# Quantising x in the first FFN: scales a word apart, the scaling product on GpSimd, a third PSUM pair

**Profiler page.** The page is one execution under the profiler, slowest core; times in us unless marked ns, Lnnn a source line. Parts: engine busy times, 40 slices in busy tenths (PEclk is TensorE's granted clock), DMA queues, the critical chain, the costliest instruction groups (busy, mean ns, idle before and its releaser), DMA issues.

```text
span 1584.0 us, 26585 instructions; the slowest of 8 cores (1572.9 to 1584.0 us)
## 1 busy us (share of the span) xinstructions
PE 1368.3 (86%) x8800; PEld 753.6 (48%) x8800; DVE 1118.9 (71%) x1518; ACT 796.8 (50%) x1013; POOL 348.1 (22%) x365
## 2 busy tenths in 40 slices
PE   0455778999996999997999999957999999999996
PEld 0232333555553454455666666633545545455553
DVE  7975774888765999935666777645776776777762
ACT  5683553888753665534555555433434433433431
POOL 5541221655531323301122222110000000000000
PEclk9977998999998999998999999979999999999998
DMA  7459695687852589823233321183001001001000
GB/s 196 152 158 213 150 155 168 189 251 231 279 193 78 163 264 321 274 79 140 91 118 117 149 96 45 51 289 124 27 28 54 28 28 50 31 27 41 28 14 27
DMA packets 53574, 202.50 MB, mean 128 GB/s; under 512 B 6144, under 2 KB 8448, under 8 KB 48448
## 3 DMA queue, kind: packets, MB, share of 16 engines
q1 hardware_dynamic: 52896, 192.15, 36.1%
q0 software_dynamic: 544, 8.65, 4.9%
HBM read 143.89 MB, written 73.92 MB: 138 GB/s over the span
## 4 chain that ended last, share of the span: by engine, by line
PE 63%; DVE 19%; issue 7%; DMA 6%; ACT 3%; DVEq 1%; POOL 1%; SPq 1%; ACTq 0%; POOLq 0%
PE psd L635 10%; PE psg L614 9%; PE psu L614 9%; PE psg L546 6%; PE psP L702 6%; PE psu L546 6%; DMA s_h<-hc 4%; PE psd L570 4%; PE psP L723 4%; DVE bmh L1261 2%; DVE hq L1279 2%; PE psT L520 2%; DVE wbm L1261 2%; PE psT L590 2%; DVE wq L1279 2%
## 5 line engine op out<-in xcount | busy, mean ns | idle before, releaser
L1616 POOL TENSOR_TENSOR wl<-wl,wiv 128x1024 f32<-128x1024 f32 (+1 forms) x68 | 174.5, 2566 | 182.2 <-DVE wiv L1267 182.2
L546 PE MATMUL psg<-Wcg,xqT 128*128 128x512 bf16 (+1 forms) x768 | 183.3, 385 | 31.8 <-DVE hc L1326 29.5
L614 PE MATMUL psg<-Wg,xqT 128*128 128x512 bf16 (+1 forms) x768 | 168.9, 363 | 4.1 <-DVE hA L1429 2.7
L546 PE MATMUL psu<-Wcu,xqT 128*128 128x512 bf16 (+1 forms) x768 | 171.8, 367 | 0.0
L614 PE MATMUL psu<-Wu,xqT 128*128 128x512 bf16 (+1 forms) x768 | 168.4, 362 | 0.0
L570 PE MATMUL psd<-Wd,hqT 128*128 128x512 bf16 x704 | 160.5, 385 | 0.0
L635 PE MATMUL psd<-Wd,hqT 128*128 128x512 bf16 x704 | 156.9, 383 | 1.4 <-ACT hqT L1087 1.4
L546 PEld LDWEIGHTS psg<-Wcg,xqT 128*128 128x128 bf16 x768 | 75.8, 103 | 106.8 <-issue 48.4
L520 PE MATMUL psT<-ident,wq 128*128 128x128 bf16 x528 | 47.6, 242 | 88.6 <-DVE wq L1279 62.3
L1326 DVE TENSOR_TENSOR hc<-sg,psu 128x512 f32<-128x512 f32 x96 | 60.2, 636 | 80.6 <-PE psu L546 34.0
L546 PEld LDWEIGHTS psu<-Wcu,xqT 128*128 128x128 bf16 x768 | 76.8, 100 | 82.1 <-issue 8.5
(11 more groups left out here) (138 smaller groups left out, 2556.9 us busy)
## 6 DMA issues: line engine op xcount, KB each, us to landing
hin<-s_h SPq DMA_DIRECT2D x16, 1408.0 KB, 9.0
s_h<-hc SPq DMA_DIRECT2D x80, 256.0 KB, 4.8
xin<-x SPq DMA_DIRECT2D x32, 512.0 KB, 8.1
wl<-wgate SPq DMA_DIRECT2D x22, 512.0 KB, 4.4
wl<-wup SPq DMA_DIRECT2D x22, 512.0 KB, 4.4
wl<-wdown SPq DMA_DIRECT2D x16, 512.0 KB, 4.9
s_x<-xin SPq DMA_DIRECT2D x16, 512.0 KB, 7.1
xl<-s_x SPq DMA_DIRECT2D x16, 512.0 KB, 7.3
```

The source lines that it names most:

```text
L546: m = t.matmul(ps[n % 2][:, 0:mw], xqT0[i][:, kk * 128:(kk + 1) * 128], Wc[w][c % 3][:, kk * mw:(kk + 1) * mw], start=(kk == 0), stop=(kk ...
L614: m = t.matmul(ps[n % 2][:, 0:mw], xT[:, kk * 128:(kk + 1) * 128], z["W" + w][:, DK * m0 + kk * mw:DK * m0 + (kk + 1) * mw], start=(kk == ...
L1616: done(g.tensor_tensor(wb(x), wb(x), over16(iv, nb), ALU.mult), scaled or name + "_scaled", *key)
```

**Old kernel.**

| | before |
|---|---|
| median of 3 runs (lowest to highest) | 1582.0 us (1579.48 to 1589.29) |
| profiled execution: time / span of the slowest core | 1585.54 / 1584.0 us |
| spans of the 8 cores | 1572.9 to 1584.0 us |
| busy share of the span: PE / DVE / ACT / POOL | 86% / 71% / 50% / 22% |
| chain that ended last: PE / DVE / issue / DMA / ACT / POOL | 63% / 19% / 7% / 6% / 3% / 1% |
| idle of PE before the up pass's gate matmuls, put down to DVE's hc (L1326) | 29.5 us |
| GpSimd's scaling product of weights (L1616), 68 times | 2566 ns each |
| ScalarE's pass over a weight piece for the power of two (L946), first 300 us | 1056 ns each |

**Reference program.**

```python
def fp4_quant_dequant(x):            # along the last dim, blocks of 16
    xb = x.reshape(shape[:-1] + (shape[-1] // 16, 16))
    scale = maximum(max(abs(xb), axis=-1, keepdims=True) / 6.0, 1e-12)
    xn = xb / scale
    idx = searchsorted(_MID, abs(xn))          # nearest of 0, .5, 1, 1.5, 2, 3, 4, 6
    return (_GRID[idx] * sign(xn) * scale).reshape(shape)

def _L0_ffn_ref(x, w_gate, w_up, w_down):      # widths 1024 -> 2816 -> 1024
    fp4_linear = lambda x, w: einsum('bsk,nk->bsn', fp4_quant_dequant(x), fp4_quant_dequant(w))
    h = silu(fp4_linear(x, w_gate)) * fp4_linear(x, w_up)
    return fp4_linear(h, w_down)

x = x + 0.5 * _L0_ffn_ref(layernorm(x), w_gate, w_up, w_down)
x = x + _L0_attn_ref(layernorm(x), Wq, Wk, Wv, Wo, Wg1, Wg2, gamma, beta)   # linear attention, 16 heads
x = x + 0.5 * _L0_ffn_ref(layernorm(x), w_gate, w_up, w_down)
```

**Change tried.** In the up pass, (1) the scales of weights and of x are kept in every second word of a tile of twice the size; (2) x's scaling product goes from VectorE to GpSimd, and ScalarE gets a further pass over each x tile for the power of two (round_bits becomes lower_round); (3) gate and up have three PSUM banks each in place of two, so that a unit waits for the product of the unit three before it; (4) statistics and normalising constants of x tiles from the sixth on come one slot earlier; (5) from slot 8 to 35 a weight piece comes one slot later, and the switch of its rounding from its own slot to the next comes one slot earlier.

```diff
@@ -50,6 +50,7 @@
 XSLOT = {-2: 0, -1: 1, 0: 3, 1: 4, 2: 5, 3: 6}
 XSLOT.update({t: 2 * t + 2 for t in range(4, NT)})
 XSTEP = {s: t for t, s in XSLOT.items()}
+XSTAT = {s - (t >= 4): t for s, t in XSTEP.items()}
 XROUND = {s + (s >= 6): t for s, t in XSTEP.items()}
 HSTEP = {90: (0, "A"), 92: (0, "B"), 94: (1, "A")}
 
@@ -61,7 +62,7 @@
     if s < 8:
         return min(11 + 2 * (s - 3), 19)
     if s < 36:
-        return 19 + (s - 8) // 4 + 1
+        return 19 + (s - 5) // 4
     if s < 68:
         return 26 + (s - 35) * 29 // 32
     return min(55 + (s - 67) * 13 // 16, NP)
@@ -73,7 +74,7 @@
 
 def rounds_in(s):
 
-    return pieces_in(s) if s < LEAD else range(0) if s == LEAD else pieces_in(s - 1)
+    return pieces_in(s) if s < LEAD - 1 else range(0) if s < LEAD else pieces_in(s - 1)
 
 
 def grids_by(s):
@@ -211,7 +212,8 @@
     wl = [A(f"wl{i}", DM, F32) for i in range(5)]
     wq = [A(f"wq{i}", DM, BF16) for i in range(3)]
     wbm = A("wbm", 64, F32)
-    wsh = [A(f"wsh{i}", 64, F32) for i in range(3)]
+    apart = lambda ap: ap.rearrange("p (b t) -> p b t", t=2)[:, :, 0]
+    wsh = [apart(A(f"wsh{i}", 128, F32)[:]) for i in range(3)]
     wiv = [A(f"wiv{i}", 64, F32) for i in range(2)]
     xn0 = [A(f"xn0_{i}", DM, F32) for i in range(2)]
     xq0 = A("xq0", DM, BF16)
@@ -219,7 +221,7 @@
     mv0 = A("mv0", 2, F32)
     rs0 = [A(f"rs0_{i}", 4, F32) for i in range(2)]
     bmx0 = A("bmx0", 64, F32)
-    shx0 = [A(f"shx0_{i}", 64, F32) for i in range(2)]
+    shx0 = [apart(A(f"shx0_{i}", 128, F32)[:]) for i in range(2)]
     ivx0 = A("ivx0", 64, F32)
     low.close()
     A = sb(st)
@@ -319,6 +321,9 @@
     pst = ExitStack()
     PS = lambda n, c, d: pst.enter_context(nc.psum_tensor(n, [128, c], d))
     psd2 = PS("psd2", 1024, F32)
+    pst.close()
+    psg0 = [PS(f"psg0_{i}", 512, F32) for i in range(3)]
+    psu0 = [PS(f"psu0_{i}", 512, F32) for i in range(3)]
     pst.close()
     psg = [PS(f"psg{i}", 512, F32) for i in range(2)]
     psu = [PS(f"psu{i}", 512, F32) for i in range(2)]
@@ -539,11 +544,11 @@
                         t.wait_ge(*at("w_resident", last_piece(c, w)))
                 if c == 0:
                     t.wait_ge(*at("turned_out0", TURN0[("x", i)]))
-                if n >= 2:
-                    t.wait_ge(*at("h_made0", n - 2))
-                for w, ps, name in (("g", psg, "gate0"), ("u", psu, "gu0")):
+                if n >= 3:
+                    t.wait_ge(*at("h_made0", n - 3))
+                for w, ps, name in (("g", psg0, "gate0"), ("u", psu0, "gu0")):
                     for kk in range(DK):
-                        m = t.matmul(ps[n % 2][:, 0:mw], xqT0[i][:, kk * 128:(kk + 1) * 128],
+                        m = t.matmul(ps[n % 3][:, 0:mw], xqT0[i][:, kk * 128:(kk + 1) * 128],
                                      Wc[w][c % 3][:, kk * mw:(kk + 1) * mw],
                                      start=(kk == 0), stop=(kk == DK - 1))
                     done(m, name, n)
@@ -980,7 +985,7 @@
                 s.wait_ge(*at("gate0", n))
                 if n >= 2:
                     s.wait_ge(*at("h_made0", n - 2))
-                done(s.activation(sg0[n % 2][:, 0:mw], psg[n % 2][:, 0:mw], AF.Silu),
+                done(s.activation(sg0[n % 2][:, 0:mw], psg0[n % 3][:, 0:mw], AF.Silu),
                      "silu0", n)
             if XSTEP.get(k - 1, -1) >= 0:
                 i = XSTEP[k - 1]
@@ -990,7 +995,7 @@
             if k in XROUND:
                 t = XROUND[k]
                 if 0 <= t + 1 < NT:
-                    round_bits(s, xn0[(t + 1) % 2][:], "x0", t + 1)
+                    lower_round(s, xn0[(t + 1) % 2][:], "x0", t + 1)
                 if t + 2 < NT:
                     i = t + 2
                     r = rs0[i % 2]
@@ -1301,7 +1306,7 @@
             v.wait_ge(*at("x_normed0", i))
             if i >= 1:
                 v.wait_ge(*at("x0_scaled", i - 1))
-            block_scale(v, "x0", xn0[i % 2][:], 64, bmx0, shx0[i % 2], ivx0, i)
+            block_inverse(v, "x0", xn0[i % 2][:], 64, bmx0, shx0[i % 2], ivx0, i)
 
         def grid_x(i):
             v.wait_ge(*at("x0_rounded", i))
@@ -1324,13 +1329,13 @@
             if n >= 4:
                 v.wait_ge(*at(f"st_h{n % 4}", n - 4))
             done(v.tensor_tensor(hc[n % 4][:, 0:mw], sg0[n % 2][:, 0:mw],
-                                 psu[n % 2][:, 0:mw], ALU.mult), "h_made0", n)
+                                 psu0[n % 3][:, 0:mw], ALU.mult), "h_made0", n)
 
         for s in range(SLOTS):
+            if XSTAT.get(s, NT) + 2 < NT:
+                statistics(XSTAT[s] + 2)
             if s in XSTEP:
                 t = XSTEP[s]
-                if t + 2 < NT:
-                    statistics(t + 2)
                 if 0 <= t + 1 < NT:
                     inverse_x(t + 1)
                 if t >= 0:
@@ -1624,14 +1629,18 @@
             if s in (10, 16, 22, 28):
                 n = "qkvo"[(s - 10) // 6]
                 landed(g.dma_start(out=s_a[n], in_=dw[n]), "st_a", n)
-            if s in XSTEP:
-                t = XSTEP[s]
+            if s in XSTAT:
+                t = XSTAT[s]
                 if t + 2 < NT:
                     i = t + 2
                     g.wait_ge(*at("x_var0", i))
                     if i >= 2:
                         g.wait_ge(*at("x_normed0", i - 2))
                     inverse_root(g, mv0, rs0[i % 2], EPS, "rs_ready0", (i,))
+            if s in XSTEP:
+                t = XSTEP[s]
+                if 0 <= t + 1 < NT:
+                    scale_blocks(g, xn0[(t + 1) % 2][:], ivx0, 64, "x0", t + 1)
             for i in pieces_in(s):
                 w = WPIECES[i][3]
                 scale_blocks(g, wl[i % 5][:, 0:w], wiv[i % 2], w // 16, "w", i)
```

**Forecast.** The prediction took mostly VectorE to bound the up pass to about 118 us, then stalls on stores of h, with TensorE fully busy from 280 us; minus 7, 5 and 3 made minus 15: 1567 us, range 1552 to 1582.

**Outcome.** New time over old: 0.9923, so faster.

The changed kernel took 1570.4 us (median of 5 runs, 1567.9 to 1575.3): 0.9923 of the time before, 95% interval 0.9896 to 0.9950. Its profiled execution took 1570.1 us, the slowest core's span is 1568.3 us, against 1584.0 before.

A forecast was written before the change was run, and what follows sets the result against it.

The forecast's parts named there:

- the opening: Up pass to about 118 us: x's product off VectorE and scales apart, half counted for GpSimd and ScalarE; minus 7 us.
- between the stalls: Up pass between the two store stalls: third PSUM pair and lighter-slot statistics recover part of TensorE's idle fifth; minus 5 us.
- Scales a word apart: Weight-piece scales before 118 us: written a word apart, they stop waiting for GpSimd; some 12 times 0.4, 5 us.
- The stalls on the stores of h: Two stalls after about 118 us: TensorE may run one 3.5 us unit further ahead in each, half counted; minus 3 us.
- From 280 us on: Up pass from 280 us: TensorE busy 40.00 of 40 us, so nothing on VectorE or GpSimd can be won.
- The way to the other side: x's longer chain sets the pace, 2.5 us more in 16 tiles, casts bunch into a longer stall: 1600 us; over 1% slower 0.08.

**Why the prediction was right in its sum and wrong in its terms.**

The main cause: the kernel became 0.8% faster through the shifted slots (alone 0.9939 of the time before, interval 0.9916 to 0.9962) and the third PSUM pair (alone 0.9955, 0.9925 to 0.9985). Moving x's scaling product from VectorE to GpSimd gave nothing (alone 0.9996, 0.9983 to 1.0009). The two gains make 1.1% together and the changed kernel has 0.8%. What fits the difference is that the early switch of the weights' rounding, with the moved product beside it, costs 0.2 to 0.5%: with the switch put back alone the changed kernel took 0.9871 (0.9844 to 0.9897) of the time before, against 0.9923 (0.9896 to 0.9950) as changed, two intervals that just touch, and the last of the up pass's 96 products h (VectorE's silu(gate) times up, which frees a PSUM pair) came at 476.9 us instead of 480.5. The traces show which wait went with it. That the parts simply add up is not shown: the pair alone brought the last product forward by 3.4 us (493.9 for 497.3), while in the changed kernel taking it away cost 12.2 us (492.7 for 480.5). Nor is it shown that the moved product gives nothing beside the other parts: with the product back on VectorE the changed kernel took 0.9909 (0.9880 to 0.9937), no longer than as changed, but its last product came at 485.3 us.

The prediction gave minus 15 us for a measured minus 11.6. Its sum was nearly right, its largest term was not: what the opening lost was made up by more than it gave between the stalls and by a gain at the end of the pass that it did not have. That the two errors nearly cancelled was luck.

**The opening, given minus 7 us, lost 6.3 us at the first product** and still 5.4 at the fifth, at 121.6 us. The step was: VectorE bounds the first 118 us, x's product frees 1.2 us per tile there for some seven tiles, and GpSimd and ScalarE take half of it back. Only five of the 16 products fall before 118 us; but the step failed elsewhere. It is a sum of busy times; what counted was a chain. The timeline of the changed kernel at the third x tile, core 6:

```profile
58.97 0.55 DVE L1272 RECIPROCAL ivx<-shx 128x64 f32<-128x64 f32 x1
...
59.67 2.72 POOL L1621 TENSOR_TENSOR xn<-xn,ivx 128x1024 f32<-128x1024 f32 x1 [0.33 <-DVE ivx L1272]
...
61.83 0.61 DVE L1269 TENSOR_SCALAR wsh<-wbm 128x64 f32<-128x64 f32 x1
62.48 1.06 ACT L951 ACTIVATE xn<-xn 128x1024 f32<-128x1024 f32 x1 [4.36 <-POOL xn L1621]
...
63.62 1.15 ACT L953 ACTIVATE xn<-xn,carry 128x1024 int32<-128x1024 int32 x1
64.68 1.23 ACT L1005 ACTIVATE xn<-xin,rs 128x1024 f32<-128x1024 f32 x1
...
67.61 1.06 ACT L951 ACTIVATE wl<-wl 128x1024 f32<-128x1024 f32 x1
68.76 1.15 ACT L953 ACTIVATE wl<-wl,carry 128x1024 int32<-128x1024 int32 x1
...
70.08 1.23 DVE L1284 SCALAR_TENSOR_TENSOR wq<-wl,wsh 128x1024 bf16<-128x1024 bf16 x1 [6.98 <-ACT wl L953]
```

ScalarE stands 4.36 us until GpSimd has scaled x, then does x's two rounding passes, the next tile's normalising and two copies, and only then the weight piece that VectorE wants: VectorE waits 6.98 us. In the kernel before there was one such wait in the opening, of 3.43 us:

```profile
82.30 1.23 DVE L1279 SCALAR_TENSOR_TENSOR wq<-wl,wsh 128x1024 bf16<-128x1024 bf16 x1 [3.43 <-ACT wl L948]
```

The early switch puts a second slot's weight piece behind x on ScalarE, the moved product makes each of the waits longer. Four kernels show the two causes apart: with the product on VectorE but the switch early, two waits of 3.43 us and the first product at 89.9 us (median of the cores); with the product moved and the switch back, one wait of 4.5 us on core 6 and 86.2 us; with both, two waits of 7.0 us and 92.8 us; with the product alone moved in the kernel before, one wait of 5.2 us and 86.4 us. The last says the rest: in the opening, what VectorE saved, the longer chain took.

**Scales a word apart, given about 5 us of those, freed nothing.** The step was that a scale written to every second word would no longer wait for GpSimd. In the lines above it still takes 0.61 us, from 61.83 to 62.44, and ends as GpSimd's product ends, at 62.39 (59.67 and 2.72); with GpSimd idle it takes 0.20 us in both layouts. The reading that the scale waits for GpSimd held, the reading that the layout cures it did not: side by side a scale that began 2.16 us after a GpSimd product took 0.60 us, a word apart it takes 0.61. Before 118 us eight scales were slowed so on core 6, and not twelve; in the changed kernel thirteen are, as GpSimd has x's products too. In the first 300 us the mean rose from 295 to 359 ns; with the product back on VectorE it is 273 ns. The Trainium skill, "SBUF — State Buffer", section "Who interferes with whom", says that VectorE's tensor_scalar in a two-port mode and a GpSimd operation exclude each other for the whole instruction; the trace agrees, as the scale ends 0.05 us after the product. The Trainium skill, "VectorE: DVE Perf Modes", section "What auto-detection actually checks", names as conditions of that mode that the operands lie in SBUF and that their outermost dimensions are even or equal, and no stride; by that rule the layout would change nothing here, and the trace agrees, with 0.60 us before and 0.61 after.

**Between the stalls, given minus 5 us, more was won, and through the slots.** The step was right in place and too small, and it gave the credit to the pair and the slots alike. With the shifted slots alone the 36th product came at 269.8 us instead of 277.9, 8 us earlier; with the third pair alone at 277.9, no earlier. In the changed kernel the pair counts there too: with two pairs the 36th product came at 275.0 us, with three at 270.2. How the slots gain stands in part in the traces. The weight piece that VectorE quantised between the third and the fourth product comes behind the fourth, which with the slots alone is 5 us earlier (109.8 us instead of 114.9). The fourth product's store then goes out about 5 us ahead of the first DMA that casts an attention weight; before, it went out 3 to 5 us behind it. It lands in 13.7 to 21.4 us on seven cores and 30.8 on one, instead of 27.4 to 32.0 on all eight. The eighth product may not start before that store has landed, and comes at 131.3 us instead of 147.6 (medians of the cores, as all of these), so that the first stall finds the kernel one unit further on. By the twelfth product the whole 8 us are there (161.3 us instead of 169.3). The slots behind it are shorter as well: from the twelfth to the 20th product 39.6 us instead of 42.3; at the 36th product the gain is 8 us again. How much belongs to the place of the cast, how much to the lighter slots, and what the statistics add to the weight piece, no run took apart.

**The stalls on the stores of h, given minus 3 us because the third pair lets TensorE run a unit further ahead in each, kept their length in VectorE's wait**: 24.1 us before, 23.9 after on core 6, 16.1 to 25.3 and 13.5 to 24.4 over the cores. On core 6 the first store still took 31.9 us to land; the second stall of 29.3 us became 21.3 and 18.5 us, started 17 us earlier. Core 6 is one of three on which the store of the fourth product was still slow (30.6 to 31.9 us); on the other five it landed in 13.9 to 14.6 us. So the forecast that the stalls keep their length held for the wait in total and failed for this store on five cores. The pair alone brought the twelfth product forward by 2.5 us (166.8 for 169.3) and the 24th by 2.3, near the 3 us given, but the 36th came no earlier: it did not last. That the cast DMAs make these landings long fits where they lie, and no run took the casts away.

**From 280 us on TensorE was taken to be busy all the time, and the sum had no gain there; that was wrong.** TensorE is fully busy from 280 to 320 us, but not to the end of the up pass. All that the pair alone gained in the trace lies in the last 16 units, which took 49.5 us before and 46.1 with the pair alone (46.2 in the changed kernel, 49.6 in the changed kernel with two pairs; within 0.1 us on seven or eight cores of each). There the first tiles of h are already quantised between the units. Three lines of the timeline of the kernel before, core 6, show what that does:

```profile
476.66 3.44 PE L546 MATMUL psg<-Wcg,xqT 128*128 128x512 bf16 x8 [3.32 <-DVE hc L1326]
...
485.36 1.02 DVE L1326 TENSOR_TENSOR hc<-sg,psu 128x512 f32<-128x512 f32 x2 [6.05 <-ACT sg L983]
...
486.19 2.75 PE L546 MATMUL psg<-Wcg,xqT 128*128 128x512 bf16 x8 [2.48 <-DVE hc L1326]
```

VectorE's product waits 6.05 us for a silu that stands behind h's rounding on ScalarE, and TensorE, two units ahead at most, waits 2.48 us for the product. In this stretch TensorE stood so three times, 6.9 us in all, out of the 29.5 us that the profile put down to VectorE's products; the other 22.6 lay between 100 and 300 us. With the third pair alone VectorE waits just as long for that silu (6.05 us), and TensorE does one more unit meanwhile.

**The way to the other side**, x's longer chain setting the slot's pace at 2.5 us more in each of 16 tiles, showed in the opening and was hidden later: ScalarE waited for GpSimd's x products 14.9 us in all on core 6, at four of the 16 tiles. Its other half, casts brought together into a longer stall, did not come: VectorE waited for the stores as long as before.

**What to carry to other kernels.**

Taking work off the busiest engine can buy nothing if the path through the engines that take it over is longer and another engine does its work in order behind it: follow the first item that waits, not the busy shares. Moving work of an in-order engine from one slot to another was worth more here than taking work away from it, and a part of that may have come from what the move let go first, a store ahead of a large DMA. A further PSUM buffer paid where the engine that empties PSUM had other work between two emptyings, also in a stretch other than the one where TensorE seemed most idle. When a change has several parts, time each alone, and look at them together as well: here two parts gave 0.6 and 0.45% alone, one gave nothing alone, and one cost 0.2 to 0.5%. Read a stall on all cores before calling it unchanged: here the core shown was one of three of eight on which the first one was.

**What the runs showed of the hardware.**

A tensor_scalar of 64 values on VectorE (float32, SBUF to SBUF) beside a GpSimd product mostly took 0.61 us instead of 0.20 and ended with it, whether its results lay side by side or a word apart. Its time followed what was left of the product: on core 6 it ranged from 0.19 to 0.61 us in the kernel before (17 of them) and from 0.27 to 0.94 in the changed one (19), and all but one ended 0.04 to 0.06 us after the product (the one 0.11). GpSimd's product of 128x1024 values took 2.67 us on average for x, 2.2 times VectorE's 1.225 us, and it needs a ScalarE pass of 1.06 us beside it for the factor that VectorE's instruction had included. It took 1.93 us in the five cases in which VectorE stood idle beside it, and 2.72 us beside most of a VectorE grid (92 cases in the two traces).

The 256 KB store of the fourth product took 26.7 to 32.0 us on all 24 cores of the three kernels in which it went out some 4 us behind the first 2 MB cast DMA, and under 22 us on 28 of the 40 cores of the five kernels in which it went out some 5 us ahead of it (13.1 us at the least, 31.9 at the most).
